# Matmuls of constants in front of TensorE's waits in a decoder layer's attentions, and the first part of the mixture's row work taken into cross-attention

## The chip, the core and the metric

One core of a Trainium2 chip runs the whole kernel. The metric is the device time of one execution in microseconds (us), taken as the median of several runs. TensorE (PE) is the matmul engine, VectorE (DVE), ScalarE (ACT) and GpSimd (POOL) are the others that compute; SyncE (SP) issues most of the transfers.

## What is computed

The reference is one decoder layer on x, 16 batches of 128 rows of 256 elements, in fp32:

```python
x = x + self_attention(layernorm(x))            # 16 heads of 16, one shared k and v, causal
x = x + cross_attention(layernorm(x), ctx, pos) # 32 heads of 8, rotary positions on q and k
x = x + ffn(layernorm(x))

def ffn(h):                                     # 2048 rows
    probs = softmax(h @ router_w.T)             # 16 experts
    top_vals, top_idx = top_k(probs, 4)         # shares, renormalised to sum 1
    routed = sum over the 4 of share * (silu(h @ w_gate[e]) * (h @ w_up[e])) @ w_down[e]   # inner width 176
    shared = (silu(h @ sh_gate) * (h @ sh_up)) @ sh_down                                    # inner width 704
    return routed + sigmoid(h @ sh_gate_w) * shared
```

Both softmaxes of the attentions subtract the row maximum, which the kernel does by computing the scores twice: once to get the maximum, once shifted by it.

## The kernel before, in words

The kernel has two blocks of instructions, one for both attentions (`attention`) and one for the feed-forward part (`mixture`). In a block each engine has its own list of instructions in a fixed order and runs ahead until it waits for a semaphore. A block ends for all engines together: no engine starts its list of the next block before the others have finished theirs. Where a helper takes a semaphore and a value, the engine waits there until the semaphore has at least that value.

**Attentions.** The work is a software pipeline written out by hand. Step t of self-attention (`self_attention`, t from -7 to 17) has on each engine a piece of the work of several batches; cross-attention (`cross_attention`) has steps c = t - 19, from -8 to 34, and each of its steps does half the heads of one batch, c = 2b + u. Where both are active, self-attention's piece comes first. On TensorE a step is: `shifted` (the second scores, with the subtracted maximum as an extra row), the transposed maxima (`turn_max`), `values`, `scores` (the first scores, for a later step: c + 2 in self-attention, c + 3 in cross-attention), then transposes and projections of other batches. VectorE takes the maxima from PSUM (L380, L381; L718, L719), the normalisations (L711), the rotation (L705) and the sums onto x (L692). ScalarE does the exponentials (L736) and copies out of PSUM. POOL does the power for the inverse deviation and the other half of the rotation; SP stacks q and k by DMA (L665, eight transfers a batch), writes the transposed negated maxima into the stacks (L658) and loads the context (L654).
In the ramp (c below 0) TensorE transposes batches of normalised rows for cross-attention (L884) while self-attention ends; in the drain (c from 29 on) the last batches pass through sums, transposes and the output projection alone (L850, L871, L891).

**Mixture.** VectorE takes moments of all 16 batches of x (L1269, L1272), POOL makes the inverse deviations, four batches at a time (L1154, L1156), VectorE normalises (L1281), and SP stores the rows to DRAM, from where they are gathered later. There are four tiles of 512 rows (n = 0 to 3). For each, TensorE transposes (L1443), ScalarE copies it out (L1215) and casts it (L1216), VectorE subtracts to get a low part (L1287), TensorE multiplies by the router's weights (L1452) and transposes the logits. Then TensorE begins the shared expert's units for the first two tiles (`hidden`, L1475 to L1487, and `down`, L1499; six units a tile); between them stand the matmuls that count ranks (`rank_sums`, L1506 and L1508, after the third unit) and those that fill the table of slots (`table_part`, L1518). VectorE in the meantime goes through the router's chain (L1318 on): maxima, softmax, top 4, ranks, table. The shared expert's weights are loaded at the start of this block into room that expert weights use later, cast by ScalarE (`split_hi`, L1206) and their low parts made by POOL (L1162). From 470 us on come 79 blocks of routed rows with gathered input (L1547 to L1574), then the rest of the shared expert and the sum of the routed rows (L1428).

## Time and profile before

| | us |
|---|---|
| runs | 735.72, 739.42, 746.05 |
| median | 739.42 |
| the profiled execution | 732.41 |
| its span, first to last instruction | 730.6 |
| TensorE busy | 668.4 (91%) |
| VectorE busy | 379.7 (52%) |
| ScalarE busy | 287.1 (39%) |
| POOL busy | 326.4 (45%) |
| granted TensorE clock, mean | 0.958 of full |

The span is the time between the first and the last instruction that the profile holds; the execution's own time is measured around it. An idle time in brackets is what the engine waited just before the row's instruction, and the name behind the arrow is the work that released it. The granted clock has two levels: 1.00 is 2.4 GHz, 0.50 is 1.2 GHz.

### The profile page before, as it was taken

The page shows a single profiled execution, that of the slowest core. Times are in us where ns is not written, and L with a number is a line of the kernel's source. Part 1 is how long each engine was busy: PE and PEld are TensorE (multiplying, and loading weights), DVE is VectorE, ACT ScalarE, POOL GpSimd, SP SyncE. Part 2 cuts the span into 40 slices and gives each one's busy share as a digit, 9 for nine tenths or more (in the row PEclk, how much of TensorE's full clock was granted, in tenths as well). Part 3 has the DMA queues.
Part 4 walks back from the last instruction along what each step waited for, and adds up shares of the span by engine and source line. Part 5 has one row for each costly group of instructions (what it writes and reads, how often), then busy time and mean ns, then how long its engine had stood idle before and what let it go on. Part 6 is the DMA issues. An engine that isn't in the chain of part 4 may idle for free. (4 is left out here: it accounts for less than half of the span.)

```text
span 730.6 us, 18365 instructions
## 1 busy us (share of the span) xinstructions
PE 668.4 (91%) x6839; PEld 511.6 (70%) x6839; DVE 379.7 (52%) x814; ACT 287.1 (39%) x646; POOL 326.4 (45%) x421
## 2 busy tenths in 40 slices
PE   4799999876899999999875899899999999999997
PEld 4677777545787878787752588667777777777885
DVE  3566654436466666665417899643222222222678
ACT  1455555431244444444533622133433333333321
POOL 2357644343112121211004532567777777776332
PEclk9999999989699999999976999999999999999999
DMA  7000000001121111111006891133333333332871
GB/s 211 14 14 10 10 10 14 14 16 26 21 35 29 34 29 33 30 33 25 11 2 205 220 253 33 32 93 102 106 104 101 102 107 103 102 102 88 286 254 43
DMA packets 49556, 55.85 MB, mean 76 GB/s; under 512 B 8462, under 2 KB 43776, under 8 KB 49472
## 3 DMA queue, kind: packets, MB, share of 16 engines
q1 hardware_dynamic: 39124, 33.16, 17.0%
q0 software_dynamic: 7584, 20.72, 8.9%
q8 instruction: 59, 0.97, 0.6%
q10 hardware_dynamic: 2764, 0.80, 0.5%
q14 instruction: 25, 0.20, 0.1%
HBM read 34.34 MB, written 14.55 MB: 67 GB/s over the span
## 5 line engine op out<-in xcount | busy, mean ns | idle before, releaser
L1555 PE MATMUL s<-wx,routed_out 128*128 x316 | 109.4, 469 | 0.3 <-issue 0.3
L1405 DVE TENSOR_TENSOR routed_out<-s,routed_out 128x176 f32<-128x176 f32 x79 | 27.0, 342 | 142.3 <-ACT routed_out L1252 142.1
L736 ACT ACTIVATE b_pt<-s 128x1024 f32<-128x1024 f32 x64 | 63.5, 1020 | 76.4 <-PE s L788 76.4
L1193 POOL DMA_INDIRECT slot_rows<-stage,dest x79 | 78.1, 989 | 28.9 <-issue 19.8
L1166 POOL DMA_INDIRECT routed_in<-normed_rows,token x79 | 77.2, 977 | 24.0 <-issue 20.6
L1574 PE MATMUL last<-wx,routed_out 88*128 x316 | 81.5, 380 | 0.6 <-DVE routed_out L1410 0.6
L718 DVE TENSOR_REDUCE b_mx<-s 128x8 f32<-128x1024 f32 x32 | 39.2, 1224 | 70.8 <-PE s L833 70.8
L1555 PEld LDWEIGHTS s<-wx,routed_out 128*128 128x128 f32 x316 | 54.8, 193 | 18.2 <-issue 1.7
L1174 POOL TENSOR_TENSOR h_full<-h_full,silu_gate 128x512 f32<-128x512 f32 (+1 forms) x24 | 34.8, 1450 | 69.4 <-ACT h_full L1233 69.4
L1574 PEld LDWEIGHTS last<-wx,routed_out 88*128 88x128 f32 x316 | 53.6, 190 | 5.6 <-issue 1.4
L1258 ACT COPY stage<-last 128x256 f32<-128x256 f32 x79 | 29.4, 372 | 61.5 <-PE last L1574 61.5
L680 POOL TENSOR_TENSOR b_rot<-b_by_cos,b_by_sin 128x256 f32<-128x256 f32 x16 | 12.4, 775 | 91.7 <-DVE b_by_cos L705 84.2
L1252 ACT ACTIVATE routed_out<-s 128x176 f32<-128x176 f32 x79 | 25.1, 318 | 63.6 <-PE s L1555 63.6
L380 DVE TENSOR_REDUCE a_mx<-s 128x8 f32<-128x1024 f32 x16 | 19.6, 1223 | 56.6 <-PE s L524 56.6
L833 PE MATMUL s<-b_qk 8*128 8x128 f32 x1024 | 39.4, 292 | 8.1 <-ACT b_pt L736 4.3
L1499 PE MATMUL s<-sd,h_full 128*128 128x256 f32 (+1 forms) x192 | 45.7, 382 | 0.7 <-POOL h_full L1174 0.7
L833 PEld LDWEIGHTS s<-b_qk 8*128 8x128 f32 x1024 | 33.9, 194 | 15.9 <-issue 12.3
L1428 DVE SCALAR_TENSOR_TENSOR x_sb<-wx,share,x_sb 128x256 f32<-128x256 f32 x64 | 37.7, 607 | 11.9 <-DMA wx<-slot_rows 10.2
L1499 PEld LDWEIGHTS s<-sd,h_full 128*128 128x128 f32 (+1 forms) x192 | 35.5, 189 | 6.9 <-POOL h_full L1174 1.8
L788 PE MATMUL s<-b_qk 9*128 9x128 f32 x1024 | 38.8, 289 | 1.6 <-DVE b_mx L718 1.0
L788 PEld LDWEIGHTS s<-b_qk 9*128 9x128 f32 x1024 | 32.7, 192 | 8.8 <-issue 5.9
L719 DVE TENSOR_REDUCE b_mx<-s 128x8 f32<-128x1024 f32 x32 | 38.9, 1214 | 0.0
(271 smaller groups left out, 1387.7 us busy)
## 6 DMA issues: line engine op xcount, KB each, us to landing
wx<-slot_rows SPq DMA_DIRECT2D x16, 512.0 KB, 8.8
b_qk<-b_rot SPq DMA_DIRECT2D x128, 32.0 KB
wx<-in_w_gate SPq DMA_DIRECT2D x4, 528.0 KB
wx<-in_w_up SPq DMA_DIRECT2D x4, 528.0 KB
wx<-in_w_down SPq DMA_DIRECT2D x4, 528.0 KB
x_sb<-in_x SPq DMA_DIRECT2D x4, 512.0 KB, 6.4
normed_rows<-stage SPq DMA_DIRECT2D x4, 512.0 KB, 3.6
out<-x_sb SPq DMA_DIRECT2D x16, 128.0 KB, 3.5
```

The costliest lines, as they stand in the source:

```text
L718: nc.vector.tensor_reduce(rows[:, 0:2], s2[:, 0].rearrange("p a (n k) -> p a n k", n=4), AX.X, ALU.max).then_inc(max_done, 1)
L719: nc.vector.tensor_reduce(rows[:, 2:4], s1[:].rearrange("p a (n k) -> p a n k", n=4), AX.X, ALU.max).then_inc(max_done, 1)
L736: nc.scalar.activation(pt[:, c % 2, u].rearrange("p h q -> p (h q)"), s2[:, u].rearrange("p a n -> p (a n)"), ACT.Exp, scale=HD_B ** -0.5) ...
L788: last = nc.tensor.matmul(second_bank(i)[:, P * n:P * n + P], pair[:, 1, :], pair[:, 0, :], start=(n == 0), stop=(n == 3))
L833: last = nc.tensor.matmul(first_bank(i)[:, P * n:P * n + P], pair[:, 0, :], pair[:, 1, :], start=(n == 0), stop=(n == 3))
L1166: nc.gpsimd.indirect_dma_start(out=xg[:, n % RING, :], out_offset=None, in_=normed_rows[:, :], in_offset=bass.IndirectOffsetOnAxis(ap=toke ...
L1174: nc.gpsimd.tensor_tensor(h[0:r, u % 2, :], h[0:r, u % 2, :], sg[0:r, u % 2, :], ALU.mult).then_inc(h_done, 1)
L1193: nc.gpsimd.indirect_dma_start(out=slot_rows[:, :], out_offset=bass.IndirectOffsetOnAxis(ap=dest[:, n:n + 1].bitcast(U32), axis=0), in_=ys ...
L1428: last = nc.vector.scalar_tensor_tensor(x[:, b, :], yb[:, b, D * j:D * j + D], share[:, j, b:b + 1], x[:, b, :], ALU.mult, ALU.add)
L1499: last = nc.tensor.matmul(ps, h[0:r, u % 2, cols], sd[0:r, q, :], start=(q == 0 and i % 2 == 0), stop=(q == NCH - 1 and i % 2 == 1))
L1555: last = nc.tensor.matmul(s2[:, n % 2, 0, 0:2 * FE], xT[:, n % 2, P * k:P * k + P], wx[:, bass.ds(e, 1), 2 * FE * k:2 * FE * k + 2 * FE].r ...
L1574: last = nc.tensor.matmul(last2[:, n % 2, 0:D], hT[0:FD, n % 2, P * k:P * k + P], wx[0:FD, bass.ds(e, 1), col:col + D].rearrange("p a n -> ...
```

## The change

Two things are changed.

**Fillers.** A new helper issues n matmuls of constants, the bf16 identity by n times up to 512 columns of the causal mask, into a PSUM region that is free at that place and is written anew before anyone reads it. It is called ahead of waits of TensorE, and the waits that make the region free are moved ahead of it:

- self-attention: 3 in `shifted` of batches 13 to 15, ahead of the wait for cross-attention's copied transposes; 5 in `scores` of batches 0 to 2, ahead of the waits for the stacks, the exponentials and the transposed maxima
- cross-attention: 3 in `shifted` of h = 0 to 2; in `scores` 9 for h = 2 and 4 for h = 3; 6 ahead of the transposes of batches 0 to 3 (c = -7, -5, -3, -1); in the drain 20 in all, ahead of the waits for sums (5, 3), normalised outputs (2, 4) and their transposes (2, 2, 2)

That makes 90 fillers.

**Work of the mixture taken into cross-attention.** VectorE takes the moments of all 16 batches as soon as a batch is final, from step 12 on, one batch in each of steps 12 to 19, then in every odd step, the last (batch 15) in step 34, the last step of the block. POOL makes the inverse deviations there, the last four also in step 34. VectorE normalises batches 0 to 7 in steps 20 to 27, and SP stores them in steps 24 and 28. SP loads the shared expert's gate and up weights in step 4 into room of their own, which self-attention's exponentials used before. In the mixture the rows of tiles 2 and 3 alone are left to normalise; casting the transposed rows goes to VectorE for tiles 0 and 1, and for tiles 2 and 3 it stays on ScalarE, but behind the copy of the logits and a wait for all low parts of the weights. The shared expert's units wait for the low part of their own tile and no longer for all four. One small copy of VectorE (`slot_no`) moves behind the top 4, and the last loads of expert weights no longer wait for the low parts of the shared weights.

The diff, cut to its core:

```diff
+def moments_at(b):
+    return max(MOMENTS_AT + b, 2 * b + (5 if b < NB - 1 else 4))
+def busy(nc, g, dst, n):
+    cols = dst.shape[-1]
+    for _ in range(n):
+        nc.tensor.matmul(dst, g["identb"][:], g["mask_s"][:].rearrange("p c n -> p (c n)")[:, 0:cols], start=True, stop=True)
...
@@ self_attention, shifted and scores
-            need(pe, g["cross"]["xcT_done"], crossed(b))
+            if crossed(b) > 0:
+                busy(nc, g, s2[:, 0, 0, :], 3)
+                pe.wait_ge(g["cross"]["xcT_done"], crossed(b))
...
+            need(pe, max_done, 2 * b)
+            if b < 3:
+                busy(nc, g, s1[:, 1, :], 5)
+            pe.wait_ge(stack_in[b % SL], 16 * 4 * (b // SL + 1))
@@ cross_attention, shifted, scores, drain, transposes
+            if h < 3:
+                busy(nc, g, s2[:, 1, 1, :], 3)
...
+            if h in (2, 3):
+                busy(nc, g, s1[:, 1, :], 14 - 5 * (h - 1))
+            if u == 0:
+                pe.wait_ge(qk_in[b % SL], STACK * (b // SL + 1))
...
+            if c > DRAIN:
+                busy(nc, g, s1[:, 1, :], 5 if c < NH else 3)
             pe.wait_ge(sums_out, b + 1)
...
+            if c > DRAIN:
+                busy(nc, g, s1[:, 1, :], 2 if c < NH else 4)
             pe.wait_ge(o_normed, b + 1)
...
+            if c < 0:
+                busy(nc, g, s2[:, 1, 0, :], 6)
+            pe.wait_ge(xn_done, b + 1)
+            pe.wait_ge(ctx_in[b % 2], 16 * (b // 2 + 1))
...
+            if c >= DRAIN:
+                busy(nc, g, s1[:, 1, :], 2)
             pe.wait_ge(oT_done, b + 1)
...
@@ rows_ahead, new
+    def vector(dve, c):
+        for b in range(NB):
+            if c == moments_at(b):
+                dve.wait_ge(g["cross"]["x_added"], b + 1)
+                moments(dve, b)
+        if ROWS_AT <= c < ROWS_AT + 2 * BT:
+            normalised(dve, c - ROWS_AT)
+    def gpsimd(pool, c):
+        for n in range(NB // BT):
+            if c == moments_at(BT * n + BT - 1):
+                deviations(pool, n)
+    def sync(sp, c):
+        if c == FETCH_AT:
+            fetch(sp)
+        for n in range(2):
+            if c == ROWS_AT + BT * n + BT:
+                store(sp, n)
...
@@ mixture, ScalarE
             for n in range(NR):
-                if n:
-                    act.wait_ge(lgT_done, n)
-                    act.wait_ge(x_lo, n)
+                if n >= 2:
+                    act.wait_ge(x_lo, n - 1)
                 for a in range(2):
                     act.wait_ge(trx_done, 2 * n + a + 1)
...
-                if n >= 1:
-                    split_hi(2 * n - 2)
-                    split_hi(2 * n - 1)
+                if n < 2:
+                    for q in range(3 * n, 3 * n + 3):
+                        split_hi(q)
                 act.wait_ge(lgT_done, n + 1)
                 need(act, logit_done, n)
                 nc.scalar.copy(lgT, s2[0:NE + 1, 0, 0, :]).then_inc(lgT_out, 1)
+                if n >= ET:
+                    act.wait_ge(w_lo, NCH)
+                    act.wait_ge(x_full, 2 * n + 2)
+                    nc.scalar.copy(xhi[n], xf[n]).then_inc(late_hi, 1)
@@ mixture, VectorE
+            def parts(n):
+                dve.wait_ge(x_full, 2 * n + 2)
+                if n < ET:
+                    nc.vector.tensor_copy(xhi[n], xf[n]).then_inc(x_hi, 1)
+                    dve.wait_ge(x_hi, n + 1)
+                else:
+                    dve.wait_ge(late_hi, n - ET + 1)
+                nc.vector.tensor_tensor(xlo[n], xf[n], xhi[n].bitcast(F32), ALU.subtract).then_inc(x_lo, 1)
+            last_rows(2)
+            parts(0)
+            last_rows(3)
+            for n in range(1, NR):
+                parts(n)
@@ mixture, TensorE
-                pe.wait_ge(x_lo, NR)
-                pe.wait_ge(x_hi, 2 * NR)
+                pe.wait_ge(x_full, 2 * NR)
+                pe.wait_ge(x_lo, t + 1)
```

## Rows read from the trace of the kernel before

**Rows 1.** The page: granted TensorE clock in 40 equal slices, tenths

```profile
PEclk9999999989699999999976999999999999999999
```

**Rows 2.** Table of stretches at the lower clock: busy us (instructions), clock, DMA share

```profile
38.30:41.50 3.20, 3.20 (x37) 2.98 (x30) 1.78 (x2) 0.37 (x1) 1.40 (x3) 0.50 0.04 10
140.70:144.00 3.30, 3.30 (x38) 1.24 (x34) 0.00 (x0) 2.20 (x4) 1.64 (x4) 0.50 0.01 2
157.80:164.40 6.60, 6.22 (x33) 3.09 (x34) 0.00 (x0) 2.84 (x4) 3.22 (x6) 0.50 0.25 43
181.70:195.20 13.50, 11.41 (x125) 9.92 (x129) 5.77 (x7) 2.85 (x5) 0.79 (x3) 0.50 0.14 25
372.80:379.50 6.70, 5.74 (x66) 3.75 (x58) 0.42 (x1) 2.11 (x3) 0.00 (x0) 0.50 0.01 2
383.10:396.50 13.40, 6.67 (x16) 3.17 (x16) 10.25 (x39) 2.26 (x5) 5.34 (x15) 0.50 0.70 234
```

**Rows 3.** Timeline of TensorE at the start: start us, us, instruction, count [idle before]

```profile
24.18 1.78 PE L524 MATMUL s<-a_k,a_q 16*128 16x128 f32 x32
...
30.25 0.44 PE L519 MATMUL s<-mask_s,identb 32*32 32x512 bf16 x16 [0.93 <-ACT a_mT L434]
```

**Rows 4.** Timeline of TensorE in the mixture: two full-width matmuls in sequence

```profile
411.32 0.40 PE L1487 MATMUL s<-early_hi,sgu 128*128 128x512 f32 x1
411.56 0.39 PE L1485 MATMUL s<-early_hi,sgu 128*128 128x512 f32 x1
```

**Rows 5.** Timeline of TensorE where cross-attention starts

```profile
139.85 1.37 PE L480 MATMUL s<-a_q,a_k 17*128 17x512 f32 x8 [0.66 <-ACT b_xcT L769]
...
148.61 1.14 PE L480 MATMUL s<-a_q,a_k 17*128 17x512 f32 x8
...
152.91 1.13 PE L564 MATMUL s<-woT,a_oT 128*128 128x256 f32 x4
156.70 0.44 PE L884 MATMUL s<-ident,b_xn 128*128 128x128 f32 x2 [2.66 <-DVE b_xn L711]
...
157.90 2.09 PE L480 MATMUL s<-a_q,a_k 17*128 17x512 f32 x8 [0.66 <-ACT b_xcT L769]
...
163.47 1.55 PE L564 MATMUL s<-woT,a_oT 128*128 128x256 f32 x4
...
181.91 2.09 PE L833 MATMUL s<-b_qk 8*128 8x128 f32 x32 [3.07 <-DMA b_qk<-b_rot]
```

**Rows 6.** Timeline of the last steps, all engines

```profile
377.80 1.92 PE L811 MATMUL last<-b_pt,b_v 128*32 128x128 f32 x32
...
382.46 0.44 PE L871 MATMUL s<-ident,b_o 128*128 128x128 f32 x2 [0.91 <-DVE b_o L728]
...
383.36 2.07 PE L891 MATMUL last<-wout,b_oT 128*128 128x256 f32 x4 [0.46 <-ACT b_oT L765]
```

**Rows 7.** Timeline of the seam and of the mixture's first part, all engines

```profile
385.47 0.43 DVE L692 TENSOR_TENSOR x_sb<-last,x_sb 128x256 f32<-128x256 f32 x1 [3.07 <-PE last L891]
...
386.21 0.24 POOL L1138 IOTA iota_i<- 128x128 int32 x1 [43.55 <-POOLq L913]
...
391.11 1.97 PE L1443 MATMUL s<-ident,stage 128*128 128x128 f32 x8 [5.67 <-DVE stage L1281]
...
393.21 1.05 POOL L1156 TENSOR_TENSOR m_rstd<-m_rstd,ln_pow 128x4 f32<-128x4 f32 x1
...
399.43 1.89 PE L1452 MATMUL s<-stage,wr 128*17 128x512 f32 x4 [0.95 <-ACT stage L1215]
...
401.05 3.29 DVE L1281 TENSOR_SCALAR stage<-x_sb,m_mv,m_rstd 128x256 f32<-128x256 f32 x4
...
410.96 0.42 DVE L1318 TENSOR_REDUCE red<-last 128x16 f32<-128x256 f32 x1 [1.41 <-PE last L1459]
...
419.29 0.29 PE L1506 MATMUL last<-chosen_b,lower 128*128 128x272 bf16 x1
```

**Rows 8.** Groups of VectorE by line, 200 to 372 us: busy us, mean ns, idle before

```profile
L718 DVE TENSOR_REDUCE b_mx<-s 128x8 f32<-128x1024 f32 x28 | 34.3, 1224 | 62.4 <-PE s L833 62.4
...
L696 DVE BATCH_NORM_STATS2 b_stats<-x_sb 128x6 f32<-128x256 f32 x11 | 4.6, 417 | 0.0
```

More of the change, by code:

```diff
@@ L894, in cross_attention, with shared_raw, rows_ahead, moments @@
     return sync, gpsimd, vector, scalar, tensor
+def shared_raw(g):
+    return g["shared_room"][:, 0:2 * KC * FS].rearrange("p (w k n) -> p w k n", w=2, k=KC)
+def rows_ahead(nc, io, g):
+    x, xn, stats, mv, rstd = g["x"], g["rows"], g["m_stats"], g["m_mv"], g["m_rstd"]
+    BT = TT // P
+    def moments(dve, b):
+        nc.vector.bn_stats(stats[:, b, :], x[:, b, :]).then_inc(g["ln_stats"], 1)
+        dve.wait_ge(g["ln_stats"], b + 1)
+        nc.vector.bn_aggr(mv[:, b, :], stats[:, b, :]).then_inc(g["ln_aggr"], 1)
+    def deviations(pool, n):
+        four = slice(BT * n, BT * n + BT)
+        pool.wait_ge(g["ln_aggr"], BT * n + BT)
+        nc.gpsimd.tensor_tensor(rstd[:, 0, four], mv[:, four, 1], g["ln_eps"][:, 0:1].broadcast_to([P, BT]), ALU.add).then_inc(g["eps_done"], 1)
+        pool.wait_ge(g["eps_done"], n + 1)
+        nc.gpsimd.tensor_tensor(rstd[:, 1, four], rstd[:, 0, four], g["ln_pow"][:, 0:1].broadcast_to([P, BT]), ALU.pow).then_inc(g["rstd_done"], 1)
+    def normalised(dve, b):
+        n, i = b // BT, b % BT
+        if i == 0:
+            dve.wait_ge(g["rstd_done"], n + 1)
+        last = nc.vector.tensor_scalar(xn[:, n % 2, i, :], x[:, b, :], mv[:, b, 0:1], rstd[:, 1, b:b + 1], ALU.subtract, ALU.mult)
+        if i == BT - 1:
+            last.then_inc(g["xn_done"], 1)
+    def store(sp, n):
+        sp.wait_ge(g["xn_done"], n + 1)
+        sp.dma_start(g["normed_rows"][TT * n:TT * n + TT, :].rearrange("(i p) d -> p i d", p=P), xn[:, n % 2]).then_inc(g["xn_stored"][n % 2], 16)
+    def fetch(sp):
+        sp.wait_ge(g["self"]["pv_done"], NB)
+        for w, name in enumerate(("sh_gate", "sh_up")):
+            for k in range(KC):
+                sp.dma_start(shared_raw(g)[:, w, k, :], io[name][P * k:P * k + P, :]).then_inc(g["raw_in"], 16)
+    def vector(dve, c):
[15 more added lines that the diff above has]
+                store(sp, n)
+    return {"normalised": normalised, "store": store, "vector": vector, "gpsimd": gpsimd, "sync": sync}
@@ L903, in attention @@
     b = g["cross"]
+    rows = g["ahead"]
     first, last = a["steps"][0], b["steps"][1] + BEHIND
@@ L1047, in mixture @@
         early_lo = first_half.enter_context(nc.sbuf_tensor("early_lo", [P, ET, KC, TT], F32R))
-    xhi = [early_hi[:, t] if t < ET else late_hi[:, t - ET] for t in range(NT)]
-    xlo = [early_lo[:, t] if t < ET else late_lo[:, t - ET] for t in range(NT)]
+    xhi = [early_hi[:, t] if t < ET else late[:, 0, t - ET] for t in range(NT)]
+    xlo = [early_lo[:, t] if t < ET else late[:, 1, t - ET] for t in range(NT)]
     early = sb("routed_in", [P, ET * KC * TT])
@@ L1617, in build @@
             })
+            g["ahead"] = rows_ahead(nc, io, g)
             with ExitStack() as tmp:
```

125 lines of the change are left out of this document (47 added, 78 removed).

## The prediction

> **What bounds the kernel now.** I read the page first: TensorE is busy nearly everywhere and its granted clock is full in almost all slices; the exceptions are slices near 190 us and near 370 to 400 us [rows 1]. A table of stretches then gives the places where the clock stood at its lower level (1.2 instead of 2.4 GHz). In the attentions TensorE is itself busy in most of each stretch, so it works at half speed on the path that sets the end [rows 2]; one more stretch of this kind, 24.7 to 27.9 us, isn't shown. The timelines say what came before each fall: a wait of TensorE. In the start it waits for the transposed maxima [rows 3]; where cross-attention starts it waits for VectorE's normalised rows (2.66 us) and for the stacked q and k (3.07 us) [rows 5]; in the last steps for ScalarE and VectorE in turn [rows 6]. Between 200 and 355 us no such gap exists. The second place to look is the seam to the mixture: its first transpose runs 4.9 us after the block starts, its router chain starts 24.7 us after, its rank matmuls 33.1 us after [rows 7].
>
> **Price of one filler.** A full-width matmul of 512 columns starts 0.24 us after the one before it [rows 4]. No row shows a bf16 filler; bounds are 0.24 at full clock and twice that at half. I take 0.235: two cost 0.47, three 0.70, four 0.94, five 1.2, six 1.4, nine 2.1 us. A filler costs nothing where the wait behind it is longer.
>
> **Start (self-attention, batches 0 to 2).** Five fillers ahead of three waits. That of batch 1 is 0.93 us long [rows 3], so 0.25 stays on the path; the waits of batches 0 and 2 are 1.6 us each and cover theirs. Gain if the clock stays: the first score block took 1.78 us at half clock, half of what was in it is 0.6 to 0.9; VectorE's maximum waits for it. Take 0.6, as some of it ran before the fall. The stretch at 38.3 us is TensorE busy throughout, 3.20 us, and the work behind it is gapless: 1.6. Sum 0.6 + 1.6 - 0.25 = **2.0**.
>
> **Start of cross-attention.** Six fillers before the transposes of c = -7, -5, -3 lie in waits of 1.86, 2.66 and 1.55 us (the longest is shown). Three before the shifted scores of self-attention lie in 0.66 us twice, but at 148.61 us nothing is waited for: +0.70 [rows 5]. The first low stretch (3.30 us busy) gives back 1.65. Net 0.95. The second: from L480 to the end of L564 took 7.12 us at half clock (157.90 to 165.02) against 5.43 at full clock a step before (148.61 to 154.04) [rows 5]: 1.7. The third, 181.7 to 195.2 us, held 11.41 us of work [rows 2]: half is 5.7, some 0.6 of it beside ScalarE, leaving 5.1. Nine fillers (2.1 us) fit into the wait of 3.07. But behind that wait come six more at c = -1, where TensorE waits for nothing, and three before the shifted scores of h = 1: 1.4 + 0.7 = 2.1 added. Net 3.0. Sum **5.6**. What is late next, if all this works, is DVE's chain sum, reciprocal, rotation, normalisation ahead of L884 and the stacks' DMAs: they start from TensorE's own results, so they move along with it.
>
> **The last steps.** The 20 fillers of the drain stand in waits of about their own length. Two matmul groups of 2.07 us (one shown) and one of 1.92 ran at half clock on the path [rows 6]: 1.0 + 1.0 + 0.9 = **2.9**. ScalarE's two exponentials (1.94 us) cover what else was slow there.
>
> **Rows, moments and raw weights moved into cross-attention.** VectorE gets 16 pairs of moments, 0.42 us and less than that again each, and 8 normalisations like L711's. It waits 62.4 us for scores over 28 steps, 2.2 per step, and the busiest step gets about 1.0 us [rows 8]: nothing. POOL idles there. SP gets four loads (1.4 MB) in step 4 and two stores of 512 KB in steps 24 and 28, behind the step's own transfers; the next urgent one (negated maxima into the stack) is issued a step, about 5 us, later. Cost 0; if the load still held the queue then, TensorE would wait up to 2 us once. With no cover at all it would be 16 times 0.6 and 8 times 0.4, 13 us; the 2.2 us of waiting in each step speaks against that.
>
> **The seam.** One term costs. The moments of batch 15 need the last sum (385.47 us), and POOL's power for four columns takes 1.05 us [rows 7]. The next block starts once every engine is through: POOL's first operation of it came 0.74 us after that sum's start. It will come after 0.35 (sum) + 0.45 (statistics) + 0.25 (aggregation) + 0.35 (POOL's addition) + 1.05 (power) + 0.3 (the seam itself) = 2.8 us, where all but the statistics, the power and 0.74 less the sum's 0.43 are estimates from the spacing of the same operations: **+2.1**. In the block TensorE then starts transposing at once: -4.7. The rounds of transposes and logits (4.2 us in all but the first) lose a cast on ScalarE (-0.45, two rounds) and the fourth gains the 1.0 us cast of tile 2 less 0.45. So shared expert work starts 5.0 earlier. But ahead of the router VectorE must now wait for ScalarE's cast of tile 3 (1.0), subtract (1.2) and do three small operations (0.5), against 0.4 before: the router starts only 5.0 - 2.3 = 2.7 earlier. The rank matmuls ran at 419.29, 8.33 us behind the router's first row [rows 7], TensorE getting there only 0.3 us after its input was ready. So the gain is set by VectorE: 3.0, and TensorE, 5 us early, stands still 2 us in front of the ranks. Behind them TensorE works without a gap up to 465 us in the trace, the table groups being ready when it comes to them, so there it is again the bound.
> The casts of early tiles move to VectorE, beside POOL's weight splits. Four normalisations that overlapped those splits took 3.29 us [rows 7] instead of about 4 times 0.42 (the width of the statistics in [rows 8]). If every pair of operations alternates, tile 1's low part is done at 17.0 instead of 11 to 12 us into the block, and ScalarE's next copy waits 1.65 us for it; if they slip by each other, 0. I take 0.8.
> The Trainium skill, SBUF — State Buffer, section "SBUF: two separate sides", says that VectorE operations in a two-port mode or with two SBUF inputs and GpSimd operations hold a shared port pair exclusively, the loser blocking for the whole instruction. By that rule the 1.65 is right; the row of 3.29 us agrees, while the subtractions beside POOL (1.2 us each) show little of it.
> Seam in all: +2.1 - 3.0 + 0.8 = **-0.1**, practically nothing. Bounds: -2.5 (full clock from the first transpose, no sharing) to +2.
>
> **Sum.** 2.0 + 5.6 + 2.9 + 0.1 = 10.6; some fillers will not hold the clock, so 10. Against the profiled execution, 732.41 us (span 730.6), that is 722.4. The three runs shown lie 3.3 to 13.6 above it, their median 7.0. The program is the same, and nothing in its data changes, so I hold part of that for clock falls that other executions have and this one doesn't; an estimate: of 7.0, 5 stay. **727.5 us**, 1.6% faster.
>
> **Rivals.**
> - Fillers miss in part: they stand where they should but the clock still falls in the three stretches at cross-attention's start (there TensorE still stands idle 1.3 us in the wait of 2.66). For: the clock fell at 372.7 us although TensorE had worked in most of the 2 us before. Against: fillers use the full array. Priced with the third stretch staying low, where its 3.0 are lost and its two uncovered groups of fillers cost double (4.2): 5.6 becomes -1.6, the sum 2.0 - 1.6 + 2.9 + 0.1 = 3.4, and with the 5 kept for the median 734.
> - The shared port takes its whole price, 0.85 more, everything else as forecast: 728.4.
> - The fillers give more: the spread of 735.7 to 746.1 is all clock. Then the median falls by 10 plus 5 to 7: 723.
> - Slower: fillers run at half clock because the fall comes before them. Then each costs 0.42 to 0.47, and they outlast their waits: c = -1 alone 2.6, nine of them 0.9 beyond 3.07 us, the drain 8.4 - 5.0 = 3.4, the others 7.5: +14.4 at most, 754; with half of them 747. It decides where the clock is already low when the first filler of a wait starts: at 181.9 us this needs a fall before 179. Against it: all low stretches but the last began in or right behind a wait that now is filled.
>
> **Chances.** Forecast 0.52, misses 0.2, port 0.08, more 0.15, slower 0.05. About 2%, 14.8 us, is what a measurement of this kernel can tell from no change: faster than 724.6 are the fourth case's larger part and a fifth of the forecast's scatter and offset, 0.33; slower by over 2% needs nearly all fillers at half clock, 0.03. The range of 717 to 739 takes in the seam's bounds, the rival at 734 with its offset, and 3 us of gain more than the larger case. The likeliest case's own is 721 to 733.
>
> **What would show it.** Right: granted clock 1.00 from 25 to 370 us; no fall between 181 and 195; the wait before L833's third group largely filled; the last sum 10 us earlier; mixture block 2.8 us behind that sum's start; rank matmuls about 31 us after the block's start, preceded by 2 us of idle TensorE and VectorE busy; steps between 200 and 355 us at 12.1 us per pair. Wrong: a pair of steps above 12.2 (VectorE or a store is in the way), a low stretch of clock where fillers stand, or a router start less than 2 us earlier in its block, or TensorE not idle ahead of the ranks (then my VectorE bound fails and the seam gives 3 us).

## The result, and the profile after

| | before | after |
|---|---|---|
| median, us | 738.84 (735.72 to 746.05, 4 runs) | 715.82 (714.62 to 716.69, 4 runs) |
| the profiled execution, us | 732.41 | 715.75 |
| its span, us | 730.6 | 714.0 |
| mean granted clock | 0.958 | 0.992 |

The ratio is 0.9666, 95% interval [0.9617, 0.9716]: 3.3% faster, where 1.6% was forecast. The ratios here and below leave out, on both sides, runs more than 1.5% above the fastest of their kernel; medians and ranges take in every run. Between the profiled executions the gain is 16.7 us, where 10 was forecast. The median gains 6.4 us more than that: before, it stood 6.4 above the profiled execution; after, it is the profiled execution's own time. The kernel before has one run more here than ahead of the prediction.

The page's row of the clock, against [rows 1]:

```profile
PEclk9999999999999999999998999999999999999999
```

The table of stretches after (columns as in [rows 2]: stretch, us; its length; busy us and instructions of PE, PEld, DVE, ACT, POOL; clock; DMA share; GB/s):

```profile
157.00:165.00 8.00, 6.71 (x64) 5.03 (x68) 1.97 (x7) 2.52 (x5) 3.14 (x6) 1.00 0.21 33
181.00:196.00 15.00, 14.18 (x286) 11.02 (x285) 7.40 (x12) 7.34 (x11) 3.63 (x7) 1.00 0.13 25
374.90:381.80 6.90, 5.20 (x12) 2.01 (x12) 3.97 (x7) 2.72 (x5) 4.82 (x12) 0.51 0.22 76
382.00:397.00 15.00, 12.33 (x62) 6.52 (x62) 9.46 (x13) 8.63 (x15) 5.93 (x5) 1.00 0.61 182
456.90:460.30 3.40, 3.13 (x7) 1.63 (x8) 0.00 (x0) 0.37 (x1) 2.50 (x3) 0.51 0.39 116
```

Of the stretches of [rows 2] in the attentions none is left. One is left at the seam, 6.9 us from 374.9 us on, where 13.4 stood before, and one of 3.4 us in the mixture. Before, that one was 6.9 us long:

```profile
471.70:478.60 6.90, 6.21 (x14) 3.55 (x15) 0.34 (x1) 1.24 (x4) 5.21 (x6) 0.51 0.33 99
```

The last 1.1 us of the span are low too, as before. Between 181 and 196 us TensorE now issues 286 matmuls in 14.18 busy us at full clock; before, 125 took 11.41 us at half.

The timeline of TensorE after, in the ramp (start us, us, instruction, count, the idle time before in brackets; L81 is the filler):

```profile
174.42 1.89 PE L81 MATMUL s<-mask_s,identb 128*128 128x512 bf16 x8 [0.65 <-ACT b_mT L762]
177.19 1.17 PE L854 MATMUL s<-b_qk 8*128 8x128 f32 x32 [0.88 <-DMA b_qk<-b_rot]
178.30 1.47 PE L81 MATMUL s<-mask_s,identb 128*128 128x512 bf16 x6
```

Nine fillers (one record is missing) stand where the wait of 3.07 us was [rows 5], and 0.88 us of it is left. Eight of them took 1.89 us with 0.38 for one alone, so they start (1.89 - 0.38) / 7 = 0.216 us apart; the prediction took 0.235. By the Trainium skill, TensorE: Matmul & The Clock Gate, Part 1, matmuls in sequence start, at the full clock, N / 2.4 GHz plus about 2.5 ns apart, 215.7 ns for 512 columns; the trace agrees.

The timeline of all engines at the seam and in the block behind it:

```profile
373.10 0.42 DVE L709 TENSOR_TENSOR x_sb<-last,x_sb 128x256 f32<-128x256 f32 x1 [1.57 <-PE last L920]
374.56 1.01 POOL L948 TENSOR_TENSOR m_rstd<-m_rstd,ln_pow 128x4 f32<-128x4 f32 x1
375.93 1.94 PE L1516 MATMUL s<-ident,m_rows 128*128 128x128 f32 x8 [2.87 <-PEq L1011]
378.54 3.47 PE L1525 MATMUL s<-stage,wr 128*17 128x512 f32 x4 [0.67 <-ACT stage L1298]
394.83 0.51 PE L1558 MATMUL s<-early_hi,sgu 128*128 128x512 f32 x1
396.92 0.41 DVE L1390 TENSOR_REDUCE red<-last 128x16 f32<-128x256 f32 x1
403.60 0.29 DVE L1406 TENSOR_SCALAR chosen_b<-rest 128x256 bf16<-128x256 f32 x1
404.04 0.29 PE L1581 MATMUL last<-chosen_b,lower 128*128 128x272 bf16 x1 [0.55 <-DVE chosen_b L1407]
```

The sum that ends the attentions starts 12.37 us earlier (385.47 in [rows 7]). The block starts 2.81 us behind it, not 0.74: 2.07 lost. Shared expert work (L1558) begins 18.9 us into the block instead of 24.5, the router's chain 21.0 instead of 24.7, the rank matmuls 28.1 instead of 33.1: 4.95 gained. From the ranks to the end another 1.3 is gained, 310.0 us instead of 311.3: the stretch of low clock in the mixture is shorter. 12.4 - 2.1 + 5.0 + 1.3 = 16.6, the difference of the spans. The 1.3 comes with this execution and not with the change: in e13, the same kernel once more, that stretch is 6.9 us again and the ranks stand 311.3 us before the end.

**Where the 12.4 come from.** By the starts of the same matmuls in the two traces: the fourth score group of self-attention comes 1.4 us earlier and another 0.85 two groups later (the first comes 1.1 us later, 25.31 against 24.18, for a reason that lies ahead of the first filler: the first projections, L591 and L594, took 1.91 and 1.06 us against 1.47 and 0.61); the second shifted group of cross-attention at h = 2 8.2 earlier in all (200.15 against 191.95), so 6.0 in the ramp; the pairs of steps from there to 345 us take 11.97 us instead of 12.09, 1.4 by h = 26; the last steps give the rest, 2.7.

### The profile page after: what moved, and what is told of

Read it like the earlier page. It is cut to its first block and busy times, and to the rows that moved or that the text cites. A ratio compares the mean times of both kernels' runs of the same rounds, so it can differ in the third digit from the quotient of the medians.

```text
span 714.0 us, 18522 instructions
## 1 busy us (share of the span) xinstructions
PE 669.6 (94%) x6914; PEld 508.0 (71%) x6929; DVE 379.3 (53%) x816; ACT 284.6 (40%) x640; POOL 324.6 (45%) x421
## 5 line engine op out<-in xcount | busy, mean ns | idle before, releaser
L1630 PE MATMUL s<-wx,routed_out 128*128 x316 | 107.8, 464 | 0.5 <-issue 0.5
L1258 POOL TENSOR_TENSOR h_full<-h_full,silu_gate 128x512 f32<-128x512 f32 (+1 forms) x24 | 33.0, 1376 | 80.1 <-ACT h_full L1319 80.1
L854 PE MATMUL s<-b_qk 8*128 8x128 f32 x1024 | 37.6, 283 | 4.2 <-ACT b_pt L753 3.3
L854 PEld LDWEIGHTS s<-b_qk 8*128 8x128 f32 x1024 | 31.9, 186 | 11.9 <-issue 9.6
```

The lines of the kernel that those rows point to most:

```text
L854: last = nc.tensor.matmul(first_bank(i)[:, P * n:P * n + P], pair[:, 0, :], pair[:, 1, :], start=(n == 0), stop=(n == 3))
L1258: nc.gpsimd.tensor_tensor(h[0:r, u % 2, :], h[0:r, u % 2, :], sg[0:r, u % 2, :], ALU.mult).then_inc(h_done, 1)
L1630: last = nc.tensor.matmul(s2[:, n % 2, 0, 0:2 * FE], xT[:, n % 2, P * k:P * k + P], wx[:, bass.ds(e, 1), 2 * FE * k:2 * FE * k + 2 * FE].r ...
```

## Experiments

All runs of a kernel come from one chip, beside 11 to 17 runs of the kernel before. The 61 runs of the kernel before that were made in five such groups lie between 732.96 and 751.53 us, median 741.95, with mean clocks from 0.959 to 0.920; a straight line through them falls by 4.3 us for each 0.01 of clock, correlation -0.95. So the kernel before is slower in most executions than in the profiled one because its clock stands low for longer; hardly anything else is in the spread. At the profiled 0.958 this line gives 734.8.

**e1: the fillers without the moved work.** The kernel before with `busy`, its calls and the order of waits that goes with them.

> The kernel before with the 90 fillers and the order of waits that goes with them, without any moved work. My forecast's theory (the moved work is worth nothing): as fast as the changed kernel, 714 to 718 us. Rival, from the two traces (block start 2.1 us later against 5.0 us won behind it): 718 to 720 us, that is 2.9 us above the changed kernel. Second rival, on the forecast's missed median: the gain in the runs' median is larger than in the profiled pair, because executions of the kernel before differ by clock falls: the fillers alone bring the median down by 18 us or more and the runs lie within 3 us of one another.

718.75 us median (718.09 to 728.98), ratio 0.9714 [0.9668, 0.9759], span 716.4. The fillers and the order of waits that goes with them give 20 of the 23 us, the moved work the other 3, which the prediction's -0.1 for the seam had left out. The intervals of the two ratios overlap, so the runs alone don't separate these 3 us from nothing; the traces show 2.9 at the seam (5.0 less 2.1).

**e2: the moved work without the fillers**, and **e3: the order of TensorE's waits alone** (`busy` in both with `range(0)`).

> The changed kernel with no fillers at all (the order of waits stays). My forecast: equal to the kernel before within 1 us. Rival: 2.9 us of moved work and some 2 us of the new order of waits faster than before, 733 to 735 us, and its runs spread as widely as those of the kernel before (10 us), the slower ones with the lower mean clock.

> The kernel before, changed only in the order of TensorE's waits in the attentions. Theory A: the order is without effect, 0 +- 1 us. Theory B, read from the steps between 200 and 355 us, where a pair of steps takes 11.97 instead of 12.09 us: the gap ahead of the even first scores shrinks by 0.12 us per pair, about 2 us in all.

e2: 743.7 us (737.21 to 757.16), ratio 1.0036 [0.9996, 1.0076]: as fast as before. e3: 750.67 us (747.01 to 756.63), ratio 1.0155 [1.01, 1.0209], 1.6% slower, which neither theory had, although its steady pairs of steps take 11.97 us as after. All four kernels of this table have the new order of waits (e1 to e3 ran on one chip, the changed kernel on another):

| median, us | without the moved work | with it |
|---|---|---|
| without fillers | 750.67 (e3) | 743.7 (e2) |
| with the 90 fillers | 718.75 (e1) | 715.82 |

So e2 is level with the kernel before because two things in it cancel: the order of waits alone costs 9 us, and the moved work wins 7 of them back (the intervals of e3 and e2 don't overlap). The moved work does not need the fillers to pay. The fillers are worth 32 us without it and 28 with it. A fall of the clock goes with e3's loss; its mean clocks are 0.912 to 0.931, and its table of stretches has:

```profile
355.80:396.80 41.00, 38.63 (x448) 29.86 (x448) 8.77 (x14) 12.55 (x19) 0.00 (x0) 0.50 0.01 2
```

TensorE is busy 38.6 of 41.0 us, all at half clock. Before, the fall in the last steps began at 372.7. Whether the order of the waits sets that off stays open: the profiled execution of e2, with the same order, has its fall from 375 us on, and the kernels with fillers have the early one in some executions too (below).

**e4: twice the fillers**, 180.

```diff
-    for _ in range(n):
+    for _ in range(2 * n):
```

> The changed kernel with twice as many fillers everywhere (180). Each costs 0.215 us by the changed kernel's trace; what doesn't fit into its wait lies on the path. Theory (the fillers fill their waits about to the end, as the rows show): 90 more of them are 19.4 us, of which the waits left over (some 5 us) hide at most 5, so 12 to 16 us slower than the changed kernel, 728 to 732 us. Rival (waits are longer than the rows show, or fillers overlap real work): under 6 us slower.

730.0 us (726.81 to 735.38), ratio 0.9858 [0.9806, 0.9911]. Three of its six runs are 726.8 to 727.9 at a clock of 0.991 to 0.992, the clock of the kernel after: 90 fillers more cost 11 us against 90 times 0.216 = 19, so some 8 us of them lay in waits. The other three are 732.1 to 735.4 at 0.977 to 0.982; in the one of them that was profiled the clock fell in the last steps, from 350.5 to 374.4 us.

**e5 to e7: the change without one group of its fillers each**: those at self-attention's start (15), where cross-attention starts, here the ramp (55), in the drain (20). Their `busy(..., n)` has n = 0.

> The changed kernel without the 15 fillers at self-attention's start. Theory A, every group of fillers pays for the low-clock stretches of its own place and no others: the stretches near 25 and 38 us come back, 2.0 us by the prediction's term, 1.4 by the distance of the third step's scores in the two traces; median 717 to 718.5, low stretches from 50 us on as in the changed kernel. Theory B, a fall depends on where the whole run stands in time, so that taking out early fillers moves the later falls too: another stretch of low clock appears or vanishes after 340 us, and the median is off from 717.5 by 4 us or more.

> The changed kernel without the fillers where cross-attention starts (those in the shifted scores of self-attention's last three batches, ahead of the transposes for c below 0, and in the shifted and first scores of h = 0 to 3). By the prediction's term +5.6 us, 721.4. Theory A, by the traces of the kernel with the moves alone against the changed one (10.6 us at h = 2 less 1.7 from the start): +8.9, 724.7, with low clock near 143, 160, 184 and 204 us and nothing new elsewhere. Theory B: the later falls move as well, and the median is off from 724.7 by 4 us or more.

> The changed kernel without the 20 fillers in cross-attention's last steps. By the prediction's term +2.9 us, 718.7. Theory A, by the traces with the moves alone and with the change (41.5 against 36.4 us from h = 26 to the last output projection): +5.1, 721, and nothing changed before 350 us. Theory B, the clock falls here in a position that differs between executions: the spread of the runs is over 8 us, where the changed kernel's was 2. If the three groups are all that the fillers give, the additions of this run and the two before it sum to the 27.9 us by which the kernel with the moves alone is slower.

| without the fillers of | median, us (runs) | ratio to before | more than 715.82 | the prediction's term |
|---|---|---|---|---|
| start | 723.23 (717.10 to 727.46) | 0.9735 [0.968, 0.979] | 7.4 | 2.0 |
| ramp | 730.27 (725.25 to 736.64) | 0.9822 [0.975, 0.9893] | 14.5 | 5.6 |
| drain | 721.84 (719.89 to 736.43) | 0.973 [0.9688, 0.9773] | 6.0 | 2.9 |
| all (e2) | 743.7 | 1.0036 [0.9996, 1.0076] | 27.9 | 10.5 |

The three sum to 27.9, what all together cost, but that equality hangs on the medians and on 715.82. Taken from the ratios (differences to 0.9666 times 740 us) the groups are worth 5, 12 and 5, in sum 21, against 27 for all; against e13's 0.9697 for the changed kernel, 3, 9 and 2, in sum 15, against 25. So it isn't shown that the groups are independent. The ramp is worth more than its term by each reckoning; for the start and the drain the sizes are rough, and the drain's 2.9 lies within them. The table of stretches and the timeline of e5 show what the terms lack:

```profile
39.10:57.80 18.70, 17.76 (x162) 13.11 (x163) 6.54 (x13) 6.65 (x14) 6.39 (x11) 0.54 0.04 9
```
```profile
40.04 0.66 PE L535 MATMUL s<-mask_s,identb 32*32 32x512 bf16 x16 [2.05 <-ACT a_mT L447]
```

Behind a wait of 2.05 us the clock stays low for 17 us. The terms were read from one execution, in which the falls at this place were 3.2 us each. In e6, likewise, the profiled execution has a fall of 6.8 us from 200 us on that the kernel before did not show, with TensorE busy throughout:

```profile
200.30:207.10 6.80, 6.80 (x61) 6.13 (x54) 3.13 (x4) 1.92 (x5) 0.20 (x1) 0.53 0.19 30
```

Its six runs fall into 725.3 to 725.8 and 734.7 to 736.6. The profiled execution of before was its fastest, 732.41 us, where the 65 other runs on record lie between 732.96 and 751.53, and only one of the 61 whose clock is on record has a higher mean clock than its 0.958 (0.959). So its falls are about the fewest and shortest that the kernel has; that the forecast's terms were read from it was bad luck.

**e8 and e17: the last power out of the seam**, the same kernel on two chips.

```diff
-        for n in range(NB // BT):
+        for n in range(NB // BT - 1):
             if c == moments_at(BT * n + BT - 1):
                 deviations(pool, n)
...
         def _(pool):
+            ahead["deviations"](pool, NR - 1)
             nc.gpsimd.iota(iota_i[:], ...)
```

> The changed kernel with POOL's last addition and power (batches 12 to 15) issued first in the mixture's block and no longer at the end of the attentions' block. Theory, the 2.1 us that the block starts later are POOL's alone: the block starts 1.3 to 1.5 us behind the last sum's start instead of 2.8, the rest follows 1.3 us earlier, median 714.5. Rival, the start of the block is then behind something else (VectorE's statistics, the store), or POOL's weight splits come later by the same amount and the router's chain gives it back: 715.8, no change.

> The kernel of e8 (POOL's last power in the mixture's block, no fillers from step c = 25 to 28) again, on the chip of e18. Theory, it has the long fall in the drain in about 10 of 35 executions as the other kernels without those fillers: one to three of 6 are 721 or more, the rest 713.3 to 715. Rival, none: then e8's two were of that chip.

714.42 (713.3 to 724.13) and 713.81 us (712.74 to 714.79), ratios 0.9646 [0.9594, 0.9698] and 0.9641 [0.9588, 0.9694]. The timeline of e17 at the seam:

```profile
372.24 0.42 DVE L709 TENSOR_TENSOR x_sb<-last,x_sb 128x256 f32<-128x256 f32 x1 [1.57 <-PE last L920]
373.67 1.06 PE L1517 MATMUL s<-ident,m_rows 128*128 128x128 f32 x8 [1.47 <-PEq L1011]
```

The block starts 1.43 us behind the last sum instead of 2.81; TensorE stands 1.47 us instead of 2.87, its first transposes take 1.06 us instead of 1.94, and no fall follows: expert work starts 17.1 us into the block instead of 18.9. The profiled execution of e8, the same kernel, has the short stand but a fall right behind it, so that the matmuls of the logits take as long as after:

```profile
383.70 1.06 PE L1517 MATMUL s<-ident,m_rows 128*128 128x128 f32 x8 [1.47 <-PEq L1011]
385.50 3.42 PE L1526 MATMUL s<-stage,wr 128*17 128x512 f32 x4 [0.73 <-ACT stage L1299]
```

Over all traces: behind a stand of 2.87 us these first four matmuls of the logits, 1.89 us at full clock, took 2.65 to 3.60 us in all ten (the changed kernel, e2, e4 to e7, e10, e12 to e14; in e2 and e7 the clock was low before the stand already); behind one of 1.47 us they did so in one of five (e8, and not e15 to e18). This is the best version. All 12 runs have a median of 714.1, all 10 of the changed kernel (with e13) one of 716.6; without the two of each that are over 720, they are 712.7 to 714.8 and 714.6 to 718.1.

**e9: twelve more fillers at the seam.**

```diff
                 if t == -5:
                     ready["tensor_out"](pe)
+            busy(nc, g, g["s1"][:, 1, :], 12)
```

> The changed kernel with 12 more fillers at the end of TensorE's list of the attentions' block, behind the last output projection. Theory, the low clock from 374.9 us on comes from the 2.87 us in which TensorE stands still at the seam: the stretch (6.8 us, in which the first rounds of transposes and logits ran) goes, 1.5 to 2 us are gained in the block, median 714. The block must not start later, since the fillers (12 times 0.215, 2.6 us) end before POOL's power does. Rival, the rounds there wait for ScalarE's copies and VectorE's casts anyway: no change, 715.8.

717.23 us (713.7 to 730.07), ratio 0.9649 [0.9596, 0.9702]. TensorE's timeline of e9:

```profile
373.99 2.75 PE L81 MATMUL s<-mask_s,identb 128*128 128x512 bf16 x12
377.05 1.06 PE L1517 MATMUL s<-ident,m_rows 128*128 128x128 f32 x8 [0.30 <-PEq L1011]
391.14 2.58 PE L1526 MATMUL s<-stage,wr 128*17 128x512 f32 x4 [1.70 <-ACT stage L1299]
```

The fall at the seam goes, the first transposes run at full clock, and the second round comes 3.6 us after them, not 6.0. But then TensorE stands 1.70 us for ScalarE's copy of the fourth tile, the clock is low from 392 to 399 us, and expert work starts 17.9 us into the block: 1.0 gained. The rank matmuls don't keep it (28.2 us into the block, as after), since an operation of VectorE ahead of them takes 1.28 us instead of 0.29, beside a multiplication of POOL:

```profile
403.34 1.29 POOL L1259 TENSOR_TENSOR h_full<-h_full,silu_gate 128x512 f32<-128x512 f32 x1 [1.34 <-ACT h_full L1320]
403.51 1.28 DVE L1407 TENSOR_SCALAR chosen_b<-rest 128x256 bf16<-128x256 f32 x1
```

The median is that of no gain, as the rival has it, but not for the rival's reason alone: two of the six runs, 713.7 and 714.0 at a clock of 0.995, are as fast as the theory has it, three are 717.2 to 717.9 at 0.988 and one is 730.07.

**e12: two more multiplications of POOL beside the router's chain.**

```diff
             for u in range(EARLY):
                 product(u)
+                if u == 1:
+                    for a in range(2):
+                        nc.gpsimd.tensor_tensor(spare[:, a, :], x[:, 0:2, :]..., x[:, 2:4, :]..., ALU.mult)
```

> The changed kernel with two more multiplications of POOL (128x512, into room that nothing reads) behind the second unit of the shared expert, so that POOL works while VectorE writes chosen_b. Theory, VectorE's operation ahead of the rank matmuls, 0.29 us now and 1.14 before, waits until POOL's instruction ends: it takes 0.8 to 1.5 us, the router's chain to the ranks 8.0 to 8.5 instead of 7.12, and the rank matmuls come 0.9 to 1.4 us later. Rival, the 0.85 us of before had another cause: the operation stays at 0.29.

```profile
410.44 0.16 DVE L1407 MATCH_REPLACE8 rest<-top,pr 128x20 f32<-128x20 f32 x1
...
411.24 2.53 POOL L1265 TENSOR_TENSOR spare<-x_sb 128x512 f32<-128x512 f32 x2
...
411.53 1.11 DVE L1410 TENSOR_SCALAR chosen_b<-rest 128x256 bf16<-128x256 f32 x1
412.57 1.23 DVE L1411 CAST chosen_b<-chosen 128x16 bf16<-128x16 f32 x1
...
413.85 0.29 PE L1585 MATMUL last<-chosen_b,lower 128*128 128x272 bf16 x1 [2.44 <-DVE chosen_b L1411]
```

There is one run, 725.71 us, with the fall of the last steps; the router's chain is read from its trace. Two operations of VectorE, 0.29 and 0.17 us after, take 1.11 and 1.23: each ends when one of POOL's two multiplications (about 1.27 each) does. The ranks come 9.0 us behind the router's start (404.85) instead of 7.12. The match-and-replace operations beside POOL's multiplications just before keep their 0.16. The Trainium skill, SBUF — State Buffer, section "SBUF: two separate sides", says that GpSimd operations and those VectorE operations that run in a two-port mode or have two SBUF inputs take a shared port pair exclusively, the loser waiting for the whole instruction. The trace agrees for the two operations; in which mode they and the match-and-replace run, no trace shows.

**e10, e11, e13, e15, e16, e18: the fall in the last steps.** In e3, e4, e7, e8 and e12 a long stretch of low clock begins between 340 and 356 us, in work without a wait over 0.5 us. e13 is the changed kernel once more. The others put more fillers there: e10 11 of them from step c = 25 on (4, 4 and 3; the expectations call them 15, but the traces hold 101 of them in all and not 105); e11 the same with e8's and e9's edits; e15 and e18 the same with e8's; e16 16 more than e15.

```diff
             if h in (2, 3):
                 busy(nc, g, s1[:, 1, :], 14 - 5 * (h - 1))
+            if c >= 25:
+                busy(nc, g, s1[:, 1, :], 1)
...
+            elif c == DRAIN:
+                busy(nc, g, s1[:, 1, :], 3)
             pe.wait_ge(o_normed, b + 1)
...
+            elif c >= 25:
+                busy(nc, g, s2[:, 1, 0, :], 2)
             pe.wait_ge(oT_done, b + 1)
```

> The changed kernel with 15 more fillers from step c = 25 on: one ahead of the exponential's wait in the first scores of c = 25 to 28, two ahead of the output projection of c = 25 and 27, three behind the last exponential's step c = 29. There a stretch of low clock of 24 to 41 us began in four of the profiled executions (345, 350, 355, 340 us), within work that has no wait over 0.8 us, once q and k of the last batch are projected. Theory, it is the lack of full-width matmuls from c = 24 on that lets the clock fall: with them no run falls there, the runs lie within 2 us of each other, and the mean granted clock is 0.985 or more in each; median 715 to 716.5. Rival, four fillers in 12 us are too few or the fall has another cause: one run in four is still 722 or more.

> The changed kernel with POOL's last power first in the mixture's block, the 12 fillers at the end of the attentions and the 15 from step c = 25 on. If the three are independent: 715.8 less 1.4 less 1.7, 712.7, with no run above 716. If the low clock at the seam is inherited from the drain and not caused by the stand, 714.4 as with the late power alone. The seam is then 1.3 us shorter than the 12 fillers, so up to 1.0 us of them could hold up the block's start.

> The changed kernel itself once more, on the same chip as the three kernels below. Four runs of it lie between 714.6 and 716.7 us, while e1, e8, e9 and e12, with the same fillers from step c = 25 on, had a run with a fall in the drain 5 times in 19. Theory, the changed kernel has them as well: of 6 runs one or two are 722 or more, the others 715 to 716.5. Rival, its position in time spares it: all 6 within 714.5 to 717.

> The changed kernel with POOL's last power in the mixture's block and the 15 more fillers from step c = 25 on, without those at the seam. If the two are independent: 714.4 as for the late power alone plus at most 0.7 for fillers that outlast their waits, 715.0, with no run above 717. If four fillers do too little, a run has a shorter fall, 10 us of low clock in place of 24, and is 719 to 721.

> As the one before, with four fillers in place of one ahead of the exponential's wait in the first scores of c = 25 to 28 and four in place of two ahead of the output projections of c = 25 and 27, 16 more. They outlast their waits (0.23 and 0.46 us): 16 times 0.215, +3.4 us, 718.4. Theory, full-width matmuls between the narrow ones hold the clock up: no run falls there in 6, all within 2 us of each other. Rival, the falls have another cause: one or two of 6 are 6 us or more above the rest, which the kernel with one and two fillers would show as well.

> The kernel of e15 (the same with the 15 late fillers) again, on the chip of e17. Theory, no long fall, 715.4 to 718 in all 6 as in e15: the mean of its runs is below that of e17, its best run is 1.5 to 2 above e17's best, the price of fillers that outlast their waits. If one of the six is above 721, four fillers don't hold the clock but only make a fall rarer.

The changed kernel does have the fall: e13's six runs are 715.4 to 718.1 four times and 725.4 twice. The profiled one is of the second kind. Its table and its timeline of TensorE:

```profile
330.00:341.80 11.80, 10.87 (x222) 8.93 (x225) 7.89 (x14) 5.30 (x9) 1.41 (x2) 1.00 0.18 32
341.80:365.80 24.00, 23.32 (x280) 18.41 (x278) 8.73 (x16) 7.78 (x13) 1.30 (x2) 0.50 0.08 26
```
```profile
340.35 1.01 PE L873 MATMUL last<-gather,b_sums 128*128 128x72 f32 x8
341.59 1.94 PE L807 MATMUL s<-b_qk 9*128 9x128 f32 x32 [0.24 <-issue]
343.46 0.80 PE L815 MATMUL s<-nident,b_mx 128*128 128x128 f32 x2
344.19 1.94 PE L830 MATMUL last<-b_pt,b_v 128*32 128x128 f32 x32
```

The first profiled execution of after had the same work at full clock:

```profile
340.00:366.00 26.00, 22.71 (x434) 17.29 (x436) 11.43 (x22) 12.62 (x21) 1.30 (x2) 1.00 0.08 26
```

434 instructions of TensorE there, 280 in 24 us here: the last output projection comes 9.5 us later (381.46 against 371.93). The longest wait in the 12 us before is one of about 0.5. In all six traces (e3, e4, e7, e8, e12, e13) the first slow matmuls are the same, the shifted scores of step c = 27; from c = 26 on no q and k are projected any more.

Medians: e10 716.34 (715.46 to 723.94), e11 717.86 (716.51 to 718.88), e15 716.5 (715.48 to 717.86), e16 721.51 (719.55 to 725.99), e18 717.08 (714.45 to 722.4). Of kernels without the late fillers (the changed one, e1, e8, e9, e12, e14, e17) 10 of 41 runs stand about 7 us or more above the rest of their kernel (e12's one run above the changed kernel). Of the 31 with them three stand 4 to 7 above, one each in e10, e16 and e18. So the theory that no run falls there missed in three of five kernels, in e16, with the most fillers, too. The profiled execution of e10 has a fall of 10 us from 345.6 us on, those of e11, e16 and e18 one of 3.5 us between 354 and 361. That is what would be seen if the fillers made the fall rarer and shorter, but so few cases don't show it, and e17, without them, had none in six. They don't pay: the 12 runs of e8 and e17 have a mean of 715.4, falls included, the 12 of e15 and e18 one of 717.1. e16's price is 5.0 us over e15 for 16 fillers (4.3 without its two highest runs), where 3.4 was expected.

e11 was to give 712.7 if its three edits were independent, and gave 717.86, 5 above. Its trace shows one reason: its block starts 2.85 us behind the last sum, not 1.43 as in e17, so the 12 fillers hold up the start that the late power had brought forward, 1.4 us where up to 1.0 was expected. The rest stays open.

**e14: the order of the waits undone.**

```diff
+            if u == 0 and h not in (2, 3):
+                pe.wait_ge(qk_in[b % SL], STACK * (b // SL + 1))
             need(pe, max_done, 2 * h)
             need(pe, mT_out, h // 2)
...
-            if u == 0:
+            if u == 0 and h in (2, 3):
                 pe.wait_ge(qk_in[b % SL], STACK * (b // SL + 1))
```

> The changed kernel with the wait for the stacked q and k ahead of the waits for the maxima again, as it was, in the first scores of every batch of cross-attention but the second. Theory, the 0.12 us per pair of steps (12.09 against 11.97) come from this order: the pairs are 12.09 again, h = 26 is reached 1.3 us later, median 717.2. Rival, they come from the moved row work or from nothing in the order: 11.97, 715.8.

722.0 us, ratio 0.9761 [0.9703, 0.9819]: three runs of 717.9 to 718.6, three of 725.4 to 726.7 at the clock (0.975 to 0.978) that e13 has with the fall of the last steps. TensorE's timeline after, and in e14:

```profile
271.64 1.08 PE L830 MATMUL last<-b_pt,b_v 128*32 128x128 f32 x32
272.65 1.17 PE L854 MATMUL s<-b_qk 8*128 8x128 f32 x32
```
```profile
272.43 1.08 PE L830 MATMUL last<-b_pt,b_v 128*32 128x128 f32 x32
273.56 1.17 PE L856 MATMUL s<-b_qk 8*128 8x128 f32 x32
```

The same 32 matmuls are followed by the scores after 1.01 and after 1.13 us. A pair of steps takes 12.09 us again, and h = 26 is reached 1.6 us later. The trace names no releaser in either, so no work is seen to be waited for: the place of one wait among the others is worth 0.12 us. Why, the trace doesn't tell.

## Why the prediction was wrong

The forecast was 727.5 us with a range from 717; 715.82 came. The mechanism of the fillers was right: they stand in the waits, the clock stays up, and the attentions end earlier. The step that failed most is the size of one term, what stays of the median's distance; besides it the VectorE bound at the seam failed as a mechanism, and the order of the waits stood at nothing. Between the profiled executions the sum was 10.6 and 16.7 came: the start 0.25, the ramp 0.4, the steady steps 1.4 and the seam 2.8 more, the last steps 0.2 less, and 1.3 behind the ranks, which are luck.

- **"Of 7.0, 5 stay": the largest miss.** Nothing of the median's distance to the profiled execution stayed: 715.82 against 715.75. The rival "fillers give more (the spread is all clock)" named the cause, though its 723 lies 7 us above what came, and this case's own numbers bear it out: the runs of before fall on a line against their clock, and e5 shows a fall of 17 us behind a wait where the profiled execution showed one of 3. Worth 5 us. It is not wholly gone, though: in e13, 2 of 6 runs of the changed kernel had a long fall, and over all 10 of its runs the median is 716.6, 0.8 above the profiled execution, where the 61 runs of before are 9.5 above theirs.
- **Start 2.0**: 1.4 by the fourth score group, 2.5 if it is counted from the first, which comes 1.1 later without the fillers' doing. The other 0.85, two groups later, is no clock: before, VectorE's copies there took up to 2.69 us beside a memset of POOL of 1.80, after, 0.46 and 0.28. At the medians the group is worth 7.4 (e5), by the ratios 3 to 5.
- **Ramp 5.6**: 6.0 in the profiled execution, 14.5 at the medians (e6), 9 to 12 by the ratios.
- **Last steps 2.9**: 2.7 in the trace, 6.0 at the medians (e7), 2 to 5 by the ratios.
- **Steady steps, 12.1 us per pair, "cost 0"**: 11.97. The order of the waits, which the prediction listed and gave no price, brings 0.12 a pair, 1.6 us by h = 26 (e14). Without fillers the same order goes with a loss of 9 us (e3), which the prediction had no term for either.
- **Seam, -0.1 net.** Its cost was right: the block starts 2.81 us behind the last sum, 2.8 predicted, and e17 shows that the power sets it. Its gain was not: 4.95 instead of 3.0. TensorE does not stand 2 us ahead of the ranks but 0.55. Two parts of the VectorE bound fell. The router starts 21.0 us into the block, not at about 22. And its chain takes 7.12 us, not 8.33: the 8.33 contained 0.85 of chosen_b waiting for POOL's multiplication (1.14 against 0.29; e12 and e9 bring such a wait back), and 0.4 in which TensorE was not there yet. I took the length of the chain as fixed, though its start relative to the expert's units moved. The rows of before:

```profile
417.34 1.29 POOL L1174 TENSOR_TENSOR h_full<-h_full,silu_gate 128x512 f32<-128x512 f32 x1 [1.21 <-ACT h_full L1233]
417.64 1.14 DVE L1334 TENSOR_SCALAR chosen_b<-rest 128x256 bf16<-128x256 f32 x1
```

- **Shared port 0.8 of 1.65.** The four normalisations did alternate with POOL's splits, 4.26 us for four. It cost nothing that can be seen on the path: tile 1's low part was done 13.8 us into the block, not 17.0, and ScalarE did not wait for it.
- **Slower, with fillers at half clock**: not in the profiled execution after, where no stretch of low clock is left among the ramp's fillers. In e15, which has the same ramp, it is seen once, 3.5 us from 179.6 us on: six fillers take 2.27 us instead of 1.47.

```profile
179.14 2.27 PE L81 MATMUL s<-mask_s,identb 128*128 128x512 bf16 x6
```

## What to carry to other kernels

Where the runs of one program spread by more than a per cent and their times follow the mean granted clock, the profiled execution shows only some of the falls: price an edit that holds the clock by the medians, not by one trace's stretches. A filler matmul costs its 0.22 us only beyond the wait that it stands in, and the end of a wait may be left empty: 0.88 and 1.36 us were here, in the ramp, and no fall followed. An operation that is moved off a long list to the end of a block, as POOL's power here, holds up every engine at the block's boundary; there the 1.4 us more in which TensorE stood still also went with a fall of the clock. And a change of order that is made along with another wants a run of its own: here e2 alone, which carries the order's cost, would have made the moved work look worthless.

## What the runs showed of the hardware that was not expected

- Once low, the clock can stay at 1.2 GHz while TensorE works without gaps: 38.6 busy of 41.0 us (e3), 23.3 of 24.0 (e13), 17.8 of 18.7 (e5). It can also fall with no wait over 0.5 us in the 12 us before (e13). Which of two executions of one program does so differs from run to run.
- A stand of 2.87 us at the seam was followed by a fall in all eight traces with a full clock before it, one of 1.47 in the same place in one of five (e8); one of 1.70 us in the block was (e9).
- Moving one wait among several, with no work seen to be waited for, changes TensorE's step by 0.12 us (e14).
- A cast of 128x16 on VectorE, 0.17 us by itself, took 1.23 beside a POOL multiplication.
